# Attention with the next image's scores computed ahead of this image's transposes, and all masks added on VectorE

### Which function is being tuned?

```python
h = h + attn(layernorm(h), Wl, bl, Wq, Wk, Wv, Wo, bo)

def attn(x, Wl, bl, Wq, Wk, Wv, Wo, bo):     # x: 64 x 142 x 128
    xh = einsum('bsi,hoi->bhso', x, Wl) + bl[None, :, None, :]
    Q, K, V = (einsum('bhsi,hid->bhsd', xh, W) for W in (Wq, Wk, Wv))
    scores = einsum('bhsd,bhtd->bhst', Q, K)
    scores = where(causal, -inf, scores)
    A = softmax(scores, axis=-1)
    F = einsum('bhst,bhtd->bhsd', A, V)
    return cat_heads(F) @ Wo.T + bo
```

### Which lines change?

The probabilities get a second set of buffers. TensorE makes the next image's main scores first, then this image's transposes, each after VectorE has read that bank's scores into the other buffers. The maximum, exponential and normalisation of an image thus happen one turn before its transposes. All masks, the tail's too, are added on VectorE in the instruction that finds the maximum. The fourth set is normalised on GpSimd. ScalarE copies the fourth transposed set before the tail's exponentials, and the output projection is issued in the next image's turn. A first turn without transposes stands ahead of the loop. In the diff, removed lines of the reordered functions are left out where the section above shows them.

```diff
-        QZ_AT = W_ELEMS - HEADS * SEQ
+        QZ_AT = W_ELEMS - HEADS * SEQ - HEADS * MAIN
+        probs_b = [region[:, QZ_AT + r * OWN * MAIN:QZ_AT + (r + 1) * OWN * MAIN] for r in range(SETS)]
+        probs = (probs_a, probs_b)
         probsT = region[:, W_ELEMS - HEADS * SEQ:].rearrange("p (r j s) -> p r j s", r=SETS, j=OWN)
...
         def st_fill(pe, u):
 
             for p in range(2):
-                nc.tensor.matmul(bank[6 + p][:, 0:2 * SEQ], identb[:, :], mask_tail[:, :, :], start=True, stop=False)
                 rows = slice(2 * HD * p, 2 * HD * p + 2 * HD)
                 for k in range(2):
                     for g in range(QUADS):
                         last = nc.tensor.matmul(bank[6 + p][BLOCK * g:BLOCK * g + BLOCK, k * SEQ:(k + 1) * SEQ],
                                                 q_tail[rows, g, 2 * p + k, :], qk[u][rows, QUADS + g, :],
-                                                start=False, stop=(k == 1))
+                                                start=True, stop=True)
                 last.then_inc(st_mm, 1)
-
-        def mask_fill(pe, r):
-            nc.tensor.matmul(bank[r][:, :], identb[:, :], mask_main[:, :, :], start=True, stop=False)
 
...
         def s_fill(pe, u):
 
@@ -812,7 +807,7 @@
                 for r in range(SETS):
                     rows = slice(HD * r, HD * r + HD)
                     last = nc.tensor.matmul(bank[r][:, g * MAIN:(g + 1) * MAIN], qk[u][rows, g, 0:MAIN],
-                                            qk[u][rows, QUADS + g, 0:MAIN], start=(r >= PE_MASKED and g == 0),
+                                            qk[u][rows, QUADS + g, 0:MAIN], start=(g == 0),
                                             stop=(g == QUADS - 1))
...
+        def o_fill(pe):
+            for r in range(SETS):
+                last = nc.tensor.matmul(bank[4][:, 0:SEQ], woT[:, r, :], catT[:, r, :], start=(r == 0), stop=(r == SETS - 1))
+            last.then_inc(o_mm, 1)
...
+            def image(i, u, first):
+                w = 1 - u
+
+                def t_fill(r):
+                    pe.wait_ge(norm_done, at(i, u, HEADS, OWN * r + OWN))
+                    settle(pe)
+                    pe.wait_ge(max_done, at(i, u, HEADS, HEADS + OWN * r + OWN))
+                    for j in range(OWN):
+                        last = nc.tensor.transpose(bank[r][:, j * MAIN:(j + 1) * MAIN],
+                                                   probs[u][r][:, j * MAIN:(j + 1) * MAIN], ident[:, :])
+                    last.then_inc(t_mm, 1)
+
+                def f_tail_fill():
+
+                    for r in range(SETS):
+                        nc.tensor.matmul(bank[4 + r // 2][:, (r % 2) * SEQ:(r % 2 + 1) * SEQ], v_own[:, r, :, :],
+                                         probsT_t[:, r, 0:SEQ], start=(r % 2 == 0), stop=False)
+
+                def f_fill(r):
+                    if r < 3:
+                        pe.wait_ge(t_ev, at(i, u, 3, r + 1))
+                    else:
+                        pe.wait_ge(ta_ev, at(i, u, 1, 1))
+                    settle(pe)
+                    for j in range(OWN):
+                        n = head_of(r, j)
+                        last = nc.tensor.matmul(bank[4 + r // 2][j * HD:(j + 1) * HD, (r % 2) * SEQ:(r % 2 + 1) * SEQ],
+                                                v_main[u][:, n * HD:(n + 1) * HD], probsT[:, r, j, :],
+                                                start=False, stop=(r % 2 == 1))
+                    last.then_inc(f_mm, 1)
+
+                pe.wait_ge(qk_ev, at(i, u, 3, 3 + 3))
+                settle(pe)
+                s_fill(pe, w)
+                pe.wait_ge(expt_done, at(i, u, 4, 2))
+                pe.wait_ge(xs_ready, at(i, u, 1, 3))
+                qk_fill(pe, u, 0)
+                pe.wait_ge(expt_done, at(i, u, 4, 4))
+                qk_fill(pe, u, 1)
+                if not first:
+                    pe.wait_ge(cat_ev, at(i, u, 2, 0))
+                    o_fill(pe)
+                pe.wait_ge(normt_done, at(i, u, 4, 4))
+                tt_fill(pe)
+                t_fill(0)
+                t_fill(1)
+                pe.wait_ge(qk_ev, at(i, u, 3, 6 + 1))
+                qk_fill(pe, u, 2)
+                t_fill(2)
+                pe.wait_ge(qk_ev, at(i, u, 3, 6 + 2))
+                v_fill(pe, w)
+                pe.wait_ge(resid, at(i, u, 1, 1))
+                pe.wait_ge(tt_ev, at(i, u, 1, 1))
+                pe.wait_ge(tb_ev, at(i, u, 1, 1))
+                pe.wait_ge(vo_ready, at(i, u, 1, 1))
+                settle(pe)
+                f_tail_fill()
+                pe.wait_ge(qk_ev, at(i, u, 3, 6 + 3))
+                settle(pe)
+                v_tail_fill(pe, w)
+                pe.wait_ge(v_ev, at(i, u, 2, 1))
+                f_fill(0)
+                t_fill(3)
+                f_fill(1)
+                pe.wait_ge(v_ev, at(i, u, 2, 2 + 2))
+                pe.wait_ge(qt_ready, at(i, u, 1, 2))
+                settle(pe)
+                st_fill(pe, w)
+                f_fill(2)
+                f_fill(3)
+            image(0, 0, True)
+            image(0, 1, False)
+            with pe.Fori(1, IMAGES // 2) as i:
                 for u in range(2):
+                    image(i, u, False)
+            pe.wait_ge(cat_ev, 2 * IMAGES)
+            o_fill(pe)
...
+            def image(i, u, head):
+                w = 1 - u
+                if not head:
+                    pool.wait_ge(st_mm, at(i, u, 2, 2))
+                    settle(pool)
+                pool.wait_ge(qk_ev, at(i, u, 3, 3 + 2))
+                settle(pool)
+                spread(w)
+                for r in range(SETS - 1):
+                    pool.wait_ge(rinv_done, at(i, u, SETS, SETS + r + 1))
+                    settle(pool)
+                    norm(w, r)
+                pool.wait_ge(v_mm, at(i, u, 2, 2 + 2))
+                settle(pool)
+                stage(w, bass.ds(i * (2 * SEQ) + (u + 3) * SEQ, SEQ))
+                pool.wait_ge(v_ev, at(i, u, 2, 2 + 2))
+                settle(pool)
+                own_values()
+                pool.wait_ge(rinv_done, at(i, u, SETS, SETS + SETS))
+                settle(pool)
+                norm(w, SETS - 1)
+                pool.wait_ge(rinvt_done, at(i, u, 1, 2))
+                settle(pool)
+                norm_tail()
+            image(-1, 1, True)
...
+            def image(i, u, head):
+                w = 1 - u
+
+                def exps(r):
+                    for j in range(OWN):
+                        n = OWN * r + j
+                        p = probs[w][r][:, j * MAIN:(j + 1) * MAIN]
+                        act.wait_ge(max_done, at(i, u, HEADS, HEADS + n + 1))
+                        nc.scalar.activation(p, p, ACT.Exp, bias=nmax[:, n:n + 1], scale=-1.0,
+                                             accum_out=rsum[:, n:n + 1]).then_inc(exp_done, 1)
+                exps(0)
+                exps(1)
+                exps(2)
+                act.wait_ge(v_mm, at(i, u, 2, 2 + 1))
+                v_evac(w)
+                exps(3)
+                act.wait_ge(v_mm, at(i, u, 2, 2 + 2))
+                v_tail_evac()
+                if head:
+                    act.wait_ge(pad_ready, PADS)
+                else:
+                    act.wait_ge(t_mm, at(i, u, SETS, SETS))
+                    nc.scalar.copy(probsT[:, SETS - 1, :, 0:MAIN],
+                                   bank[SETS - 1][:, :].rearrange("p (j s) -> p j s", j=OWN)).then_inc(ta_ev, 1)
+                for p in range(2):
+                    act.wait_ge(maxt_done, at(i, u, SETS, SETS + 2 * p + 2))
+                    tail_exps(p)
+                if not head:
+                    act.wait_ge(f_mm, at(i, u, SETS, SETS))
                     for p in range(2):
                         nc.scalar.copy(catT[:, 2 * p:2 * p + 2, :],
                                        bank[4 + p][:, 0:2 * SEQ].rearrange("p (r s) -> p r s", r=2)).then_inc(cat_ev, 1)
+            image(-1, 1, True)
...
             def tail_maxes(p):
-                nc.vector.tensor_reduce(nmax_t[:, 2 * p:2 * p + 2], bank[6 + p][:, 0:2 * SEQ].rearrange("p (k s) -> p k s", k=2),
-                                        AX.X, ALU.max, negate=True).then_inc(maxt_done, 1)
+                settle(dve)
+                for k in range(2):
+                    r = 2 * p + k
+                    nc.vector.tensor_tensor_reduce(probs_t[:, r, 0:SEQ], bank[6 + p][:, k * SEQ:(k + 1) * SEQ], mask_tail[:, k, :],
+                                                   -1.0, 3.0e38, ALU.add, ALU.min, accum_out=nmax_t[:, r:r + 1]).then_inc(maxt_done, 1)
 
             def tail_inverse():
                 nc.vector.reciprocal(rinv_t, rsum_t).then_inc(rinvt_done, 1)
             for j in range(3):
                 dve.wait_ge(qk_mm, j + 1)
                 qk_evac(0, j)
-            for p in range(2):
-                dve.wait_ge(st_mm, p + 1)
-                tail_maxes(p)
-            dve.wait_ge(expt_done, 4)
```

(135 more changed lines are left out.)

39 lines of the change are left out of this document (5 added, 34 removed).

### What does the profiler show before the change?

One profiled execution on the slowest core, in us unless ns is written; L12 is line 12 of the kernel. 1 busy time (PEld: TensorE's weight loads), 2 busy tenths in 40 slices (PEclk: granted clock), 3 DMA queues, 4 the chain that ended last, 5 costly groups with the idle time before them and its releaser, 6 DMA issues.

```text
span 2441.4 us, 65657 instructions
## 1 busy us (share of the span) xinstructions
PE 2121.5 (87%) x19577; PEld 1769.3 (72%) x19643; DVE 1407.4 (58%) x4476; ACT 1274.6 (52%) x4659; POOL 1373.6 (56%) x1993
## 2 busy tenths in 40 slices
PE   3988989999999999999996088777789999999985
PEld 3777866666666666666675076666589999999985
DVE  6777256667666676666724822222266666666655
ACT  2545336666666676666720054444455555555541
POOL 6777435555555555555530077777755556555554
PEclk7999889999999999999975598998999999999999
DMA  7899660000000000000000011111122222222239
GB/s 164 172 178 185 244 235 0 0 0 0 0 0 0 0 0 0 0 0 0 0 26 1 0 52 53 51 52 51 52 64 68 68 68 68 67 68 68 68 116 315
DMA packets 151383, 155.85 MB, mean 64 GB/s; under 512 B 27552, under 2 KB 127708, under 8 KB 149020
## 3 DMA queue, kind: packets, MB, share of 16 engines
q1 hardware_dynamic: 132278, 116.57, 18.5%
q0 software_dynamic: 19072, 38.87, 5.0%
HBM read 91.62 MB, written 63.74 MB: 64 GB/s over the span
## 4 chain that ended last, share of the span: by engine, by line
PE 51%; issue 16%; POOL 12%; DVE 10%; ACT 5%; DMA 3%; DVEq 3%; POOLq 0%; SPq 0%; ACTq 0%
POOL slot_rows L1455 9%; PE bank L1509 8%; PE bank L1528 8%; PE bank L780 6%; PE bank L575 6%; ACT work L1006 4%; PE bank L862 3%; PE bank L869 3%; PE bank L814 3%; PE bank L921 3%; PE bank L785 2%; DMA xT<-routed_rows 2%; DVEq L1548 2%; PE bank L880 2%; POOL work L700 1%
## 5 line engine op out<-in xcount | busy, mean ns | idle before, releaser
L1586 POOL DMA_INDIRECT routed_rows<-xT x300 | 344.6, 1149 | 248.5 <-DVE xT L1573 155.2
L1538 ACT ACTIVATE xT<-bank,xT 128x128 f32<-128x128 f32 x1200 | 342.1, 368 | 260.6 <-PE bank L1509 260.6
L952 POOL TENSOR_SCALAR work<-work 128x128 f32<-128x128 f32 x768 | 269.6, 372 | 219.4 <-DVE work L1099 219.4
L1455 POOL DMA_INDIRECT slot_rows<-work x288 | 278.9, 968 | 200.4 <-DVE work L1440 120.8
L1549 DVE COPY xT<-region 128x1028 f32 x302 | 214.3, 709 | 214.0 <-issue 203.3
L1509 PE MATMUL bank<-xT 128*128 128x128 f32 x2408 | 332.9, 281 | 0.0
L1528 PE MATMUL bank<-xT 128*128 128x128 f32 x2400 | 317.0, 275 | 0.0
L1509 PEld LDWEIGHTS bank<-xT 128*128 128x128 f32 x2408 | 292.9, 192 | 9.7 <-ACT xT L1538 0.2
L1528 PEld LDWEIGHTS bank<-xT 128*128 128x128 f32 x2400 | 292.1, 192 | 0.0
L1027 ACT ACTIVATE work<-bank,work 128x128 f32<-128x128 f32 x512 | 179.8, 377 | 69.8 <-DVE work L1085 69.8
L1438 DVE COPY work<-bank 128x512 f32<-128x512 f32 x72 | 49.8, 691 | 277.4 <-DMA slot_rows<-work 274.7
(11 more groups left out here) (254 smaller groups left out, 4487.9 us busy)
## 6 DMA issues: line engine op xcount, KB each, us to landing
region<-in_x_dram SPq DMA_DIRECT2D x192, 196.0 KB
slot_rows<-region SPq DMA_DIRECT2D x16, 1235.0 KB, 21.0
xT<-slot_rows SPq DMA_DIRECT2D x302, 65.0 KB, 1.8
xT<-routed_rows SPq DMA_DIRECT2D x17, 1024.0 KB, 7.8
region<-in_L_ffn_re_w_dram SPq DMA_DIRECT2D x32, 256.0 KB, 6.0
routed_rows<-xT POOLq DMA_INDIRECT x300, 2.3
slot_rows<-work POOLq DMA_INDIRECT x288, 2.3
out_dram<-xT SPq DMA_DIRECT2D x17, 256.0 KB, 5.4
```

Of the source, the lines that this page charges most:

```text
L952: nc.gpsimd.tensor_scalar(p, p, rinv[:, n:n + 1], 0.0, ALU.mult, ALU.add).then_inc(norm_done, 1)
L1455: nc.gpsimd.indirect_dma_start(slot_rows, bass.IndirectOffsetOnAxis(ap=send_to[a][:, k:k + 1], axis=0), send[a][:, k, :], None).then_inc(s ...
L1538: nc.scalar.activation(act_r[u % 2][:, k, :], bank[2 + u % 2][:, k * 128:(k + 1) * 128], ACT.Gelu, bias=tile_w[u % 3][:, 2 * HIDDEN + k:2 ...
L1586: nc.gpsimd.indirect_dma_start(routed_rows, bass.IndirectOffsetOnAxis(ap=y_to[u], axis=0), y_row[u], None).then_inc(y_sent[u], 16)
```

### How long did it take before?

| | us |
|---|---|
| median of 3 runs | 2456.59 |
| lowest, highest | 2447.01, 2461.68 |
| the profiled execution | 2444.05 |
| span of its profile | 2441.4 |

### Faster or slower?

The kernel now needs 3.5% less time.

| | median us | lowest to highest |
|---|---|---|
| before | 2453.04 | 2447.01 to 2461.68 |
| after | 2363.78 | 2355.47 to 2376.61 |

The ratio of after to before is 0.9652, with a 95% interval of 0.962 to 0.9685: 89 us less. The predicted time was 2388 us with a range of 2358 to 2425 us. The profiled execution of the kernel after took 2355.47 us, its span is 2353.7 us. The median of before is that of four runs here; three of them were known when the prediction was made.

What follows compares the result with a forecast made beforehand. TensorE was taken to set the pace: 0.9 us of mask products plus the 0.65 us stop, less new waits, net 1.15 us an image or 74 us, less 5 us for the start: 69 us off 2456.6, so 2388 us, range 2358 to 2425.

Steps and rivals of the forecast that it cites:

- TensorE sets the pace by its work: Attention stage, 13.85 us an image: TensorE at work almost throughout, with one long stop before the last value product.
- The mask products, counted as 0.9 us an image: TensorE, per image: two tail products of 0.29 us and at least one main of 0.38 us removed, about 0.9 us.
- The stop before the last value product: TensorE's 0.65 us wait for ScalarE's copy of the fourth transposed set, expected to go.
- new waits: TensorE: 0.2 to 0.3 us before the tail values and 0.1 to 0.2 us before the transposes, per image.
- The move of the fourth normalisation to GpSimd: VectorE gives up a 1.41 us multiply, gets eight more masked maxima of 0.28 us for two plain: about level or less.
- VectorE's last query/key eviction: Tail values wait for it behind sixteen masked maxima: an estimated stop of 0.2 to 0.3 us an image.
- the waits before the transposes: Added waits in the new order, put at 0.1 to 0.2 us an image.
- The feared circle: VectorE's late inverses, GpSimd's sixteen normalisations, tail normalisation: 14.2 us an image, 2479 us; chance of over 0.5% slower 0.08.
- longer start: The start before the loop, expected to cost about 5 us once.

### Why was the prediction right, and where its reasons weren't?

The kernel became 89 us faster, 3.5%, and the main cause is the new order of work: with all mask products put back on TensorE the new order alone still took 54 us less than the kernel before. It cuts the old chain that ran from one image's transposes to the next image's scores. The direction and the range were right; the gain was put at 69 us.

- **What bounded the kernel before.** The prediction said that TensorE sets the pace by its work. That step failed, though narrowly. In the old order the chain went through the transposes, VectorE's fourth inverse and multiply, the tail maxima, ScalarE's tail exponentials and its copy of the fourth transposed set, back to the last value product and the next scores. Mask products weren't on it; a busy share of 94% for TensorE hid that. With all masks moved from TensorE to VectorE and nothing else changed, the kernel took 2549.6 us, 4.2% more than before. TensorE's own work was the next limit, only 0.29 us an image away: with ScalarE's copy alone put ahead of the tail exponentials, an image took 13.58 us against 13.87, and then the mask products did lie on the chain. What their removal would give from there, without the added maxima on VectorE, wasn't measured.
- **The mask products, counted as 0.9 us an image.** This term was too large. With the four products put back into the kernel after, it took 2398.3 us, 31 us more by the ratios of each kernel to the one before, and an image 0.57 us more. TensorE's busy time an image is 1.1 us less without them, more than was counted, but half of that only turns into waiting, because TensorE's work doesn't set the new period.
- **The stop before the last value product, counted as 0.65 us an image, less 0.3 to 0.5 us for new waits.** This part, 0.15 to 0.35 us net, was far too small. The new order with all mask products still on TensorE has 12.95 us an image against 13.87 before: 0.92 us, and 54 us of time. The stop is only part of it: TensorE's idle time fell by about 0.36 us an image, and its busy time by about 0.54 us, which the prediction didn't count at all. The rows suggest why: in the new order transposes and value products come in longer runs (two sets of transposes in 1.04 us where a single one takes 0.66 us). The measured total is 1.49 us an image, where 1.15 was forecast.
- **What the order needs.** ScalarE's copy ahead of the tail exponentials gives only 17 us when it is made alone in the old order (2429.32 against 2445.89 us in the same comparison), since TensorE's own work, with the copy, is then the limit. In the new order it can't be left out: with the copy last, the kernel took 2545.5 us. How the second buffers and the scores' new place share the gain wasn't tried apart; the one needs the other.
- **The move of the fourth normalisation to GpSimd.** The prediction counted on VectorE being level in sum and gave the move no gain of its own. With it back on VectorE the kernel took 2372.72 us, a ratio to before of 0.9665 beside 0.9652: no difference.
- **The new stops of TensorE.** Forecast were 0.2 to 0.3 us for VectorE's last query/key eviction; the trace has 0.39 us. For the waits before the transposes 0.1 to 0.2 us were forecast; the tail transpose waits 0.57 us for GpSimd's tail normalisation. That one costs nothing: with the fourth normalisation on VectorE it was gone, TensorE waited as long for VectorE a little later, and the time stayed.
- **The feared circle.** The way to a slower kernel was a circle through GpSimd's normalisations of 14.2 us. The period of the kernel after is indeed set by a circle and not by TensorE's work, but by another and shorter one, 12.38 us: tail scores, tail maxima, tail exponentials, tail inverse, sixteen masked maxima, copies, query/key eviction, tail values and again tail scores. With only the tail inverse moved behind the first four masked maxima the kernel took 2309.23 us, 53 us less by the ratios. Only there does GpSimd come onto the chain, at 11.53 us an image.
- **The start and end.** About 5 us were forecast for a longer start. The spans leave 7.6 us outside the stage, but they come from the end (17.9 us longer) and not from the start (10.3 us shorter), and the start differs by as much between other runs.

That the forecast came so near is partly luck, since two errors went opposite ways: the masks were worth less than counted (0.57 against 0.9 us an image) and the order more (0.92 against some 0.25 us).

### What carries over to other kernels?

An engine that is busy 94% of the time need not be the one whose work sets the pace: follow the chain of waits through one period, and count a removed operation only if it is on it. Ask too how far the next limit is; here a chain of 13.87 us hid one of 13.58 us. Where one image's scores wait for the same banks and buffers as the last image's transposes, a second set of buffers and a turn of distance can be worth more than the work saved, and work moved to another engine may pay only after that. Then look at the in-order engine at the joint: a small operation that waits (here an inverse of 0.18 us) ahead of ready work cost 53 us.

### What did the runs show of the hardware that was not expected?

**Short stops lower TensorE's clock.** With the masks moved from TensorE to VectorE in the old order, TensorE's stops are 0.94 us and less, yet the granted clock fell after them to 0.50, the 1.2 GHz level, and the mean of 600 to 800 us was 0.93. The same stops come in every image, but in 27 of 62 images the clock stayed at 1.00; what decides between the two isn't shown. In the kernel before, with a regular stop of 0.65 us, it stayed at 1.00, and so it did in the kernel after, with stops of 0.57 and 0.39 us an image. With ScalarE's copy last in the new order, which stops TensorE for 2.67 us once an image, the mean was 0.89. Of the 1.46 us an image that moving the masks alone cost, about 0.8 us is seen at full clock (14.62 us on average against 13.85), and the rest in the images at the lower clock (15.81 us). The Trainium skill, on the page "TensorE: Matmul & The Clock Gate", section "A second HAM failure mode: psum-queue depth-cycling", tells of a kernel in which frequent small idle times between groups of matmuls make the clock go back and forth between half and full rate; this trace agrees, with the clock at 0.50 from 812.3 us on, after stops that ended at 809.24 us (0.21 us), 810.71 us (0.43 us) and 812.31 us (0.94 us).

**The tail mask products cost more than their own time.** In the new order with the mask products put back, one stands ahead of each half of the tail scores, and the products and 32 matmuls together take from 860.93 to 862.63 us, 1.70 us; without the products the 32 take 0.74 us. That is 0.96 us for two products of 0.29 us. The two halves read different halves of the partitions (rows 0 to 63 and 64 to 127) and, once nothing stands between them, take hardly longer than one half of 0.69 us. That they run at the same time in the array is inferred from these durations, and no run put the two products ahead of both halves to test it.
